# Gathering at most five items ahead of the sums in a deformable convolution

### What is the reference?

```python
om = conv(gn(x), w_offset) + b_offset          # 27 maps: dy, dx, mask for each of 9 taps
py, px = dy + (h + ky - 1), dx + (w + kx - 1)
cols = bilinear_gather(gn(x), py, px) * sigmoid(mask)     # 4 corners of every position and tap
x = x + relu(batch_norm(einsum('bckhw,ock->bohw', cols, w_conv) + b_conv))
x = x + conv(gn(x), weight) + bias
```

### What does the change do?

A constant `LEAD` of five items is new. From the sixth item of a chunk on, GpSimd also waits until the item five before it, of the same chunk, has been summed. For the first five items of a chunk it also waits for the matching item near the end of the chunk before. The gathers themselves, their number, sizes and order are the same.

```diff
+LEAD = 5
...
                         used = max(last_use(c - 1, unit) for unit in units)
                         if i < len(items(c - 1)):
                             used = max(used, i)
+                        if i < LEAD:
+                            used = max(used, len(items(c - 1)) - LEAD + i)
                         pl.wait_ge(lerped, units_before(c - 1, used + 1) * LERP)
+                    if i >= LEAD:
+
+                        pl.wait_ge(lerped, units_before(c, i - LEAD + 1) * LERP)
                     for k, t in units:
                         pl.indirect_dma_start(
```

### What does the profiler show before the change?

How to read it: one execution, slowest core, us unless ns; L and a number is a source line. 1 busy time by engine, 2 the same in 40 slices (tenths; PEclk the granted TensorE clock), 3 DMA queues, 4 the chain that set the end, 5 groups by cost and what they waited for, 6 DMA issues and landing times.

```text
span 1329.6 us, 10583 instructions
## 1 busy us (share of the span) xinstructions
PE 783.9 (59%) x2380; PEld 376.8 (28%) x2380; DVE 687.7 (52%) x2662; ACT 369.8 (28%) x1026; POOL 669.0 (50%) x731
## 2 busy tenths in 40 slices
PE   7463646655555544656555544656555556555999
PEld 4232222222122222222122122222122122135777
DVE  4337446446447446446437536536436436465664
ACT  3213224223213214313213214313213213234320
POOL 4374374373473474374464465364364364361743
PEclk8665766767766767767776767767777677666999
DMA  7364464363473374373474364374364364360011
GB/s 282 118 183 126 118 199 117 111 201 108 119 206 108 116 209 117 104 208 108 116 204 114 117 197 129 99 199 120 104 203 123 107 198 127 104 176 22 37 53 54
DMA packets 55971, 181.50 MB, mean 137 GB/s; under 512 B 10980, under 2 KB 11492, under 8 KB 55524
## 3 DMA queue, kind: packets, MB, share of 16 engines
q0 software_dynamic: 51840, 169.91, 44.4%
q1 hardware_dynamic: 3780, 10.32, 2.1%
q10 hardware_dynamic: 288, 0.59, 0.1%
HBM read 176.06 MB, written 4.72 MB: 136 GB/s over the span
## 4 chain that ended last, share of the span: by engine, by line
another core or an unknown queue 27%; PE 22%; issue 21%; DVE 19%; ACT 10%; DMA 1%; POOL 1%; ACTq 0%; DVEq 0%; SPq 0%
DVE PA L770 10%; ACT PA L557 8%; PE OMT L352 5%; PE CO L392 5%; DVE acc L770 5%; PE TP L403 4%; PE TP L477 2%; PE PA L477 2%; PE CO L477 2%; ACT cols L538 1%; PE OMT L477 1%; PE VU L477 1%; DMA g<-corner_table,idx 1%; DVE bst L688 1%
## 5 line engine op out<-in xcount | busy, mean ns | idle before, releaser
L299 POOL DMA_INDIRECT g<-corner_table,idx x648 | 612.7, 946 | 581.4 <-DVE idx L717 366.2
L770 DVE SCALAR_TENSOR_TENSOR PA<-g,wt,PA 128x128 f32<-128x128 f32 x1296 | 358.0, 349 | 496.4 <-ACT PA L557 300.0
L403 PE MATMUL TP<-ident,acc 128*128 128x128 f32 x648 | 157.4, 367 | 398.4 <-DVE acc L770 216.8
L392 PE MATMUL CO<-cols,wcs 128*128 128x384 f32 (+1 forms) x504 | 266.1, 637 | 130.0 <-issue 100.1
L538 ACT ACTIVATE cols<-TP 128x384 f32<-128x384 f32 (+1 forms) x217 | 104.9, 484 | 736.8 <-remote 364.3
L403 PEld LDWEIGHTS TP<-ident,acc 128*128 128x128 f32 x648 | 90.2, 178 | 533.7 <-DVE acc L770 280.7
L352 PE MATMUL OMT<-xn,woff 128*27 128x384 f32 (+2 forms) x450 | 231.0, 671 | 1.2 <-ACT mask L519 0.7
L770 DVE SCALAR_TENSOR_TENSOR acc<-g,wt,PA 128x128 f32<-128x128 f32 x648 | 191.5, 342 | 63.5 <-DVE acc L770 36.5
L557 ACT ACTIVATE PA<-g,wt 128x128 f32<-128x128 f32 x648 | 203.3, 358 | 9.8 <-DMA g<-corner_table,idx 8.9
L392 PEld LDWEIGHTS CO<-cols,wcs 128*128 128x128 f32 x504 | 109.8, 279 | 160.1 <-issue 113.6
L352 PEld LDWEIGHTS OMT<-xn,woff 128*27 128x27 f32 x450 | 55.7, 138 | 177.7 <-issue 174.9
(11 more groups left out here) (119 smaller groups left out, 495.7 us busy)
## 6 DMA issues: line engine op xcount, KB each, us to landing
g<-corner_table,idx POOLq DMA_INDIRECT x648
out_dram<-x SPq DMA_DIRECT2D x16, 288.0 KB, 2.1
x<-x_dram SPq DMA_DIRECT2D x3, 1152.0 KB, 8.1
wconv<-wconv_dram SPq DMA_DIRECT2D x1, 576.0 KB, 5.2
w<-w_dram SPq DMA_DIRECT2D x1, 576.0 KB
x<-x_dram ACTq DMA_DIRECT2D x1, 384.0 KB, 5.0
x<-x_dram SPq DMA_DIRECT2D x1, 384.0 KB, 4.7
x<-x_dram ACTq DMA_DIRECT2D x1, 192.0 KB, 3.5
```

The source lines that it names most:

```text
L299: pl.indirect_dma_start(out=g[:, k, t].rearrange("p q c -> p (q c)"), out_offset=None, in_=tab_d, in_offset=bass.IndirectOffsetOnAxis(ap=i ...
L392: last = nc.tensor.matmul(co_bank(c, t)[:, t * P:t * P + size], wcs[:, c // CHUNKS % 2, k, :], cols[:, s % 2, n * P:n * P + size], start=F ...
L403: last = nc.tensor.transpose(TP[s % 2][:, n * P:(n + 1) * P], acc[:, s % 3, n, :], ident[:])
L770: nc.vector.scalar_tensor_tensor(acc[:, s % 3, n, :] if q == 3 else a, g[:, k, t, q, :], wt[:, c % 2, q, t, k:k + 1], a, ALU.mult, ALU.add ...
```

### How long did it take before?

| quantity | value |
|---|---|
| median of 3 runs | 1330.88 us (1327.02 to 1339.39) |
| the profiled execution | 1331.31 us, span 1329.6 us |
| VectorE (DVE) busy | 687.7 us (52%) |
| TensorE (PE) busy | 783.9 us (59%) |
| GpSimd (POOL) busy | 669.0 us (50%) |
| ScalarE (ACT) busy | 369.8 us (28%) |
| DMA software queue | 169.91 MB, 44.4% of 16 engines' span |
| chain that ended last | unknown queue 27%, PE 22%, issue 21%, DVE 19%, ACT 10% |

### What happened to the run time?

The kernel now needs 11.7% less time.

The changed kernel takes 1176.24 us (median of 4 runs, 1170.16 to 1185.11) against 1330.12 us; the ratio is 0.8834, 95% interval 0.8802 to 0.8865. The profiled execution took 1185.11 us, its span is 1183.4 us.

What follows compares the result with a forecast made beforehand. The prediction held that no engine is full and the order of gathers and sums bounds the chunks; getting back about 160 us, half of a 320 us loss, gave 1170 us, with a range from 1070 to 1300 us.

Steps and rivals of the forecast that it cites:

- That engines starve late in a burst of gathers, until it ends, and not for want of data: After some 15 us of a chunk's gathers, VectorE makes 5, then 2 sums in 5 us, against 18 without gather traffic.
- That the supply of instructions is what is held up: Supposed reason why engines starve late in a burst: gather traffic holds up their instructions; no size of its own.
- That traffic is what holds the engines up: In a chunk's burst, gather traffic starves the engines; once a stalled sum stops GpSimd, traffic pauses and they recover.
- That five items of lead cover the landing: Between gathers and sums: five items, 14 us and more of sums, cover the 4 us that an item's gathers take.
- The sum, half of 320 us back: Late in bursts 14 us a chunk are lost, 320 us in all; half, about 160 us, was expected back.
- The way to a slower kernel, engines that make no headway while gathers run: In the chunks sums and gathers alternate; 5 us more per chunk gives about 1450 us; chance of slower 0.12.

### Why the time came out as predicted, and which step failed

The forecast was 1170 us in a range from 1070 to 1300 us; 1176.24 us was measured. The main cause of the gain is that the lead ends long runs of gathers, in which signals between engines come late. Of ScalarE's 217 copies of turned (transposed) sums, 60 started over 2 us after all that they needed was done, 490.5 us in all; in the changed kernel 35 did, 261.8 us in all. With pauses of 2.56 us after every ninth gather, no lead and everything else as before, 4 were left (11.7 us), and the kernel took 1129.21 us, 0.840 of the time before, a larger gain than the change's own (0.883). So it is the end of the run that gains, or the lower mean rate that comes with it (one gather in 1.53 us in place of 1.25), and not the tie between gathers and sums. With gathers slowed evenly to one in 1.37 us, without a stop, it took 1253.81 us against 1344.71 us, and 50 late copies were left (382.7 us).

- *That engines starve late in a burst of gathers, until it ends, and not for want of data:* right, but for its end. TensorE's turn of an item (three gathers and their nine sums) was done at 434.57 us and ScalarE's copy of it started at 446.26 us, while gathers ran; in the changed kernel a copy whose turn was done at 480.97 us started at 489.83 us, 0.39 us after the last gather that the lead allowed had started. The delay can outlast the run: the next copy of the kernel before came 6.2 us after its turn, 4.6 us after the run's last gather was issued.
- *That the supply of instructions is what is held up* (given as a supposition): this step failed. In the 20 us around that wait no packet of an instruction queue moved at all, and the engines needed none to go on. What was late was the signal: its semaphore was raised at 446.24 us by the trace. In 48 of the 60 late copies no instruction packet moved during the wait. The Trainium skill's page "Runtime: NRT & Kernel Launch", section "Instruction fetch mechanics", says that an engine refills its instructions in blocks of 16 KiB over a DMA queue of its own, mostly hidden. The trace agrees in part: 20 packets of 16 KB in one instruction queue, but 43 of 8 KB in another.
- *That traffic is what holds the engines up:* half right. With half of the bytes in each gather and the same number of gathers the time stayed (1348.63 us against 1344.71 us). With plain DMAs of the same bytes, of consecutive rows and issued by GpSimd, it fell from 1328.26 to 918.04 us at up to 388 GB/s, with no late copy. What counts is GpSimd's issuing of gathers, 946 ns each.
- *That five items of lead cover the landing:* right. ScalarE waited 7.3 us in all for rows; with three items it waited 117.9 us, and the kernel took 0.885 of the time before, no better than the 0.883 with five. (At 18 sums in 5 us, the pace of the kernel before without gather traffic, five items take 12.5 us, not the 14 and more that were reckoned; either is longer than the 4 us of an item's gathers.)
- *The sum, half of 320 us back:* the term measured 153.9 us (1330.12 less 1176.24) where 160 us stood, so its size was right. Its reason was not, so the closeness of the number is partly luck. It was said that each pause costs something and that traffic now touches every item; but three pauses of 2.56 us in each chunk of 27 gathers gave back 215.5 us (1344.71 less 1129.21). The other part stays lost since a lead of five items leaves runs that are still long: a median of 15.0 us, and up to 27.0 us, where before 38 of VectorE's 44 silences over 3 us that began in a run began 13.5 us or more into it.
- *The way to a slower kernel, engines that make no headway while gathers run:* it did not occur. At 204 to 212 GB/s of gather traffic the changed kernel made 8 to 20 summing instructions in 5 us.

A lock between VectorE and GpSimd is the nearest other explanation. The traces speak against it as the main one: the mean duration of the first two sums is 349 ns before, after and with plain DMAs, and signals from TensorE to ScalarE came up to 17.6 us late. The Trainium skill's page "SBUF — State Buffer", section "SBUF: two separate sides", says that VectorE, in some of its instructions, and GpSimd share one pair of ports as an exclusive lock and that the loser blocks for a whole instruction, while TensorE and ScalarE wait for nobody. That lock by itself reaches neither TensorE nor ScalarE, between which the signal was 11.7 us late. Nor is TensorE's clock the cause: with the pauses the kernel was faster still at a granted clock of 0.718, where it was 0.721 before and 0.740 after the change.

What stays open is by which path GpSimd's gathers delay the signals, whether plain DMAs would do so too if GpSimd issued them for 30 us on end or for scattered rows, and whether it takes a stop or only a lower mean rate to mend it.

### What carries over to other kernels?

Where all engines idle at once with the data long there, compare the end of the producer with the start of the consumer, and both with the semaphore's own record: here a gap of microseconds on a single semaphore was a late signal. Break a long run of GpSimd's gathers before it grows long; here a stop of 2.56 us after 9 gathers was worth 215.5 us, and a rate lower by a tenth only 90.9 us (1344.71 less 1253.81). Before trusting a cause that fits the direction, take it alone: pauses without the lead did better than the lead.

### What did the runs show of the hardware that was not expected?

- Signals from TensorE to ScalarE came up to 17.6 us late in an uninterrupted run of indirect DMAs from GpSimd, and VectorE's instructions that wait for its own signals started 1.40 us apart in place of 0.26 us. 38 of the 44 silences of VectorE over 3 us that began in such a run began 13.5 us or more into it.
- The delay did not depend on the bytes: 84.98 MB of gathers gave it like 169.91 MB. Plain DMAs of consecutive rows from either SyncE or GpSimd, at up to 394 and 388 GB/s, did not give it; GpSimd issued 24 of them in 12.66 us on end, where a run of 27 gathers takes 34 us.
- A plain DMA of 128 rows kept GpSimd busy for 540 ns, a gather of as many rows for 946 ns, whether the rows were 1 KB or 2 KB long.
